# Attention heads and the tokens' routing in four groups of four heads, on one core

## The diff under test

A tile of 128 rows is now four heads (32 channels) of four batches. Four groups of four heads (two tiles each) are complete at four points of the loop over heads. Within the loop TensorE transposes the next group's `ctx` and queries, starts a group's residual sum and logits (`begin`), and adds its attention (`add_attention`, with the router's weights as extra columns of the same matmuls, so that the separate logit matmuls over `oT` are gone). DVE does the group's logits, best two and members, and statistics, in `beside(h)` ahead of head h; ScalarE keeps the new `x` and normalises rows. The first statistics of `x` are in two parts, and loads are of single tiles. `kx` and `qx` hold two groups. After the loop only the last group's share of all this is left. The row masks (`at_row`) are made by DVE alone, in bf16, where GpSimd made 6 of 16; block and row numbers come by float rounding and not by integer shifts; the count of filled rows is a matmul group of its own behind the indices. Loads of weights move from the ScalarE queue to the SyncE queue; three weight buffers have memory of their own. The second half of the output stores goes to the ScalarE queue.

```diff
+        at_row = kx[:].rearrange("p s m h c -> p (s m h c)").bitcast(BF16)[:, 0:NT * P].rearrange(
+            "p (n k) -> p n k", n=NT)
+        w_pay = qx[:].rearrange("p s m h c -> p (s m h c)").bitcast(BF16)[:, 0:NT * 3 * NBLK].rearrange(
+            "p (n g k) -> p n g k", n=NT, g=3)
+        payload = C[:].rearrange("p b l -> p (b l)")[:, 4 * F:].bitcast(BF16)[:, 0:NT * 3 * NBLK].rearrange(
...
+            for g in range(NG):
+                for sems, dst, src in ((s_x, X, x), (s_ctx, C, ctx)):
+                    for n in (2 * g, 2 * g + 1):
+                        sp.dma_start(dst[:, n, :], tile_rows(src, n)).then_inc(sems[g], 16)
...
+            split_after = {5: 0, 7: 1, 9: 2, 11: 3, 13: 4, 15: 5}
+            pool.wait_ge(s_kT, 1)
...
-            pool.wait_ge(s_row, 1)
-            for n in range(ROW_DVE, NT):
-                nc.gpsimd.tensor_scalar(at_row[:, n, :], iota_r[:], row_i[:, n:n + 1], None,
-                                        ALU.is_equal).then_inc(s_row1, 1)
...
+            def evacuate_k(g):
+                act.wait_ge(s_ctr, g + 1)
+                if g >= 2:
+                    act.wait_ge(s_kv, HG * (g - 1) - 1)
+                evacuate(nc.scalar.copy, kx[:, g % 2], TB[:, 0, :], 0).then_inc(s_kT, 1)
+            def evacuate_q(g):
+                act.wait_ge(s_qtr, g + 1)
+                if g >= 2:
+                    act.wait_ge(s_qkv, HG * (g - 1))
+                evacuate(nc.scalar.copy, qx[:, g % 2], TB[:, 1, :], LEAD).then_inc(s_qx, 1)
+                nc.scalar.copy(qT[:, g], TB[:, 1, :].rearrange("p (q c) -> p q c", c=P)).then_inc(s_qT, 1)
+            def keep_x1(g):
+                act.wait_ge(s_logit, g + 1)
+                nc.scalar.copy(X[:, PAIR[g], :], X1_ps[g]).then_inc(s_kept, 1)
...
+            take_root(0)
+            evacuate_k(0)
+            evacuate_q(0)
+            evacuate_k(1)
+            wrap(1)
+            take_root(1)
+            wrap(2, 3)
+            evacuate_q(1)
+            wrap(4, 5)
             split_hi(0)
+            wrap(6)
+            evacuate_k(2)
+            wrap(7)
             split_hi(1)
+            evacuate_q(2)
+            wrap(8, 9)
+            keep_x1(0)
+            split_hi(2)
+            wrap(10)
+            evacuate_k(3)
+            wrap(11)
+            split_hi(3)
+            evacuate_q(3)
+            wrap(12, 13)
+            keep_x1(1)
+            split_hi(4)
+            wrap(14)
+            take_root(2)
+            wrap(15)
+            split_hi(5)
+            normalise(0, slice(0, 4))
+            split_hi(6)
+            keep_x1(2)
+            take_root(3)
+            normalise(1, PAIR[2])
+            split_hi(7)
+            keep_x1(3)
+            take_root(4)
+            normalise(2, PAIR[3])
...
+            query(PAIR[0])
+            for g in range(1, NG):
+                dve.wait_ge(s_x[g], 2 * 16)
+                n = statistics(PAIR[g])
+            dve.wait_ge(s_kT, 1)
+            first = mark(products(nc.vector, 0, 0))
+            settle(n)
+            n = aggregate(slice(2, B), 0)
+            settle(first)
+            wrap_products(nc.vector.tensor_copy, 0).then_inc(s_kv0, 1)
+            settle(n)
+            variance(slice(2, B), 0)
+            for n in reciprocal_root(slice(2, B), 0, 1):
+                settle(n)
+            step(tt(std[:], var[0][:], rstd[0][:], ALU.mult))
+            query(PAIR[1])
...
+            def group_logits(g):
+                dve.wait_ge(s_back, g + 1)
+                dve.wait_ge(s_qlog, g + 1)
+                step(tt(logits[:, PAIR[g], :], o_route_ps[g][0], q_logits[:, PAIR[g], :], ALU.add))
+                tt(logits[:, PAIR[g], :], o_route_ps[g][1], logits[:, PAIR[g], :], ALU.add).then_inc(s_logit, 1)
+                dve.wait_ge(s_logit, g + 1)
+                for b in (2 * g, 2 * g + 1):
+                    last = nc.vector.max(top[:, b, :], logits[:, b, :])
+                return mark(last)
+            def group_members(g):
+                for b in (2 * g, 2 * g + 1):
+                    last = nc.vector.max_index(top_e[:, b, :], top[:, b, :], logits[:, b, :])
+                step(last)
+                step(tt(chosen[:, :, PAIR[g], :], iota_e[:, PAIR[g], :].unsqueeze(1).to_broadcast([P, K, 2, E]),
+                        top_e[:, PAIR[g], 0:K].rearrange("p b k -> p k b").unsqueeze(3).to_broadcast([P, K, 2, E]),
+                        ALU.is_equal))
+                tt(member[:, PAIR[g], :], chosen[:, 0, PAIR[g]], chosen[:, 1, PAIR[g]], ALU.add).then_inc(s_member, 1)
+            def new_statistics(g):
+                dve.wait_ge(s_kept, g + 1)
+                return statistics(PAIR[g])
+            def beside(h):
+                if h == 1:
+                    nc.vector.tensor_copy(fw[:, E:CW], flip).then_inc(s_fw, 1)
+                    query(PAIR[2])
+                if h == 2:
+                    query(PAIR[3])
+                if h == 3:
+                    query_logits(0)
+                if h in (8, 12):
+                    query_logits(h // HG - 1)
+                if h == 14:
+                    query_logits(3)
+                if h in (6, 10, 14):
+                    if h == 6:
+                        dve.wait_ge(s_const, 15)
+                    settle(group_logits(h // HG - 1))
+                    group_members(h // HG - 1)
+                if h == 15:
+                    shifts(slice(0, 4))
+                if h in (7, 11, 15):
+                    pending[0] = new_statistics(h // HG - 1)
+                if h == 12:
+                    settle(pending[0])
+                    pending[0] = aggregate(slice(0, 4), 1)
+                if h == 13:
+                    settle(pending[0])
+                    variance(slice(0, 4), 1)
+                if h == 14:
+                    for n in reciprocal_root(slice(0, 4), 1, 2):
+                        settle(n)
+            pending = [0]
+            for h in range(H):
+                beside(h)
+                weighted(h)
+                if h:
+                    summed(h - 1)
+            settle(pending[0])
+            n = aggregate(PAIR[2], 1)
             summed(H - 1)
+            settle(n)
+            variance(PAIR[2], 1)
+            for n in reciprocal_root(PAIR[2], 1, 3):
+                settle(n)
+            shifts(PAIR[2])
+            settle(group_logits(3))
+            group_members(3)
+            settle(new_statistics(3))
+            settle(aggregate(PAIR[3], 1))
+            variance(PAIR[3], 1)
+            ln_chain = reciprocal_root(PAIR[3], 1, 4)
...
+            nc.vector.tensor_scalar(payload[:, :, 0, :], at_blk, part[:, 0:1], None, ALU.mult).then_inc(s_pay, 1)
+            tt(payload[:, :, 1, :], at_blk, tile_at[:], ALU.mult).then_inc(s_pay, 1)
+            for n in range(NT):
+                nc.vector.tensor_scalar(at_row[:, n, :], iota_rb[:], slot_row[:, n:n + 1], None,
+                                        ALU.is_equal).then_inc(s_row0, 1)
...
+            def begin(g):
+                pe.wait_ge(s_qT, g + 1)
+                if g in (1, 2):
+                    pe.wait_ge(s_kept, g)
+                if g == 3:
+                    pe.wait_ge(s_kT, NG)
+                for b in range(2):
                     for t in range(LT):
+                        nc.tensor.matmul(q_route_ps[g][:, b, :], qT[:, g, 2 * t + b, :], wr_c[:, t, :],
+                                         start=t == 0, stop=t == LT - 1)
+                for b in range(2):
+                    at = (2 * g + b) * (L + E)
+                    last = nc.tensor.matmul(X1_bank[g][:, b, 0:2 * CW], ident[:], x_pad[:, at:at + 2 * CW],
+                                            start=True, stop=False)
+                last.then_inc(s_route, 1)
+            def add_attention(g):
+                pe.wait_ge(s_head, HG * (g + 1))
+                pe.wait_ge(s_qlog, g + 1)
+                for b in range(2):
+                    for t in range(LT):
+                        last = nc.tensor.matmul(X1_bank[g][:, b, t * CW:(t + 1) * CW], oT[:, g, 2 * t + b, :],
+                                                fw[:, t * CW:(t + 1) * CW], start=False, stop=t == LT - 1)
+                last.then_inc(s_back, 1)
+            transpose_c(0)
+            pe.wait_ge(s_wrc, 1)
+            transpose_q(0)
+            transpose_c(1)
+            convolve(0, 1)
+            pe.wait_ge(s_pads, 1)
+            begin(0)
+            convolve(2)
+            transpose_q(1)
+            convolve(3)
+            transpose_c(2)
+            transpose_q(2)
+            convolve(4, 5)
+            pe.wait_ge(s_fw, 1)
+            add_attention(0)
+            convolve(6, 7)
+            begin(1)
+            transpose_c(3)
+            transpose_q(3)
+            convolve(8, 9)
+            add_attention(1)
+            convolve(10, 11)
+            begin(2)
+            convolve(12)
+            begin(3)
+            convolve(13)
+            add_attention(2)
```

(159 more changed lines are left out.)

372 lines of the change are left out of this document (144 added, 228 removed).

## The program it belongs to

```python
def xattn(k, v, q, ssm_kernel, D, head_dim):          # k = v = ctx, q = layernorm(x)
    kv = jnp.einsum('bhil,bhjl->bijhl', k_, v_)       # 8 x 8 products of a head's channels
    y = irfft(rfft(kv) * rfft(ssm_kernel))[..., :L]   # causal convolution over positions
    out = y + kv * D[None, None, None, :, None]
    out = jnp.einsum('bijhl,bhil->bjhl', out, q_)
x = x + xattn(ctx, ctx, layernorm(x), ...)
def ffn(x):                                           # on layernorm(x); rows are (batch, channel)
    probs = softmax(x @ Wr); topk_w, topk_idx = top_k(probs, 2)
    for i in range(8):
        output += w_i * ((silu(x @ Wg[i]) * (x @ Wu[i])) @ Wd[i])
x = x + ffn(layernorm(x))
```

## The kernel as it stood

| what | before |
|---|---|
| median of three runs | 165.67 us (165.58 to 169.85) |
| profiled execution | 165.65 us, its span 163.8 us |
| first convolution starts | 15.16 us |
| the last head's `weighted` starts on DVE | 59.63 us |
| first operation on the ranks (`more`) | 71.37 us |
| list of the rows of each block (`src_tok`) starts | 80.56 us |
| first gather (GpSimd) | 81.65 us |
| busy: PE / DVE / POOL / ACT | 131.6 / 98.7 / 101.4 / 67.8 us |

### One profiled run, no edit

The page is one execution under the profiler, slowest core; times in us unless marked ns, Lnnn a source line. Parts: engine busy times, 40 slices in busy tenths (PEclk is TensorE's granted clock), DMA queues, the critical chain, the costliest instruction groups (busy, mean ns, idle before and its releaser), DMA issues.

```text
span 163.8 us, 2752 instructions
## 1 busy us (share of the span) xinstructions
PE 131.6 (80%) x733; PEld 95.1 (58%) x734; DVE 98.7 (60%) x251; ACT 67.8 (41%) x154; POOL 101.4 (62%) x97
## 2 busy tenths in 40 slices
PE   3977999999999999701769999999999999990000
PEld 1264575654545779601317889888898888870000
DVE  0879796697988965898472444344444544420364
ACT  3079760145514430519301455555565555540000
POOL 7109699959999994009476447777777774254000
PEclk9999999999999999995585999999999999999555
DMA  4949721598555600006024213332332432111895
GB/s 144 347 115 217 246 64 36 153 275 279 158 175 181 189 7 0 0 0 224 34 66 102 79 47 93 111 120 81 111 96 96 109 95 84 64 58 74 223 348 198
DMA packets 17945, 20.88 MB, mean 127 GB/s; under 512 B 2096, under 2 KB 16464, under 8 KB 17936
## 3 DMA queue, kind: packets, MB, share of 16 engines
q1 hardware_dynamic: 10464, 9.96, 20.2%
q0 software_dynamic: 2208, 6.03, 11.8%
q10 hardware_dynamic: 5264, 4.77, 9.3%
HBM read 15.62 MB, written 5.14 MB: 127 GB/s over the span
## 4 chain that ended last, share of the span: by engine, by line
PE 69%; DMA 10%; DVE 10%; POOL 5%; issue 2%; SPq 1%; ACT 1%; ACTq 1%; POOLq 0%; DVEq 0%
PE Z L826 7%; PE Z L828 7%; PE Z L827 7%; PE x_banks L932 7%; PE x_banks L931 7%; PE x_banks L930 7%; DMA wr_sb<-in_L_ffn_Wr 4%; PE Z L930 3%; PE x_banks L944 3%; PE Z L931 3%; PE Z L932 3%; DMA oT<-choice_rows 3%; POOL kx L406 3%; PE Z L965 3%; PE x_banks L870 3%; PE Z L834 2%
## 5 line engine op out<-in xcount | busy, mean ns | idle before, releaser
L429 POOL DMA_INDIRECT choice_rows<-terms,dst_row x23 | 22.6, 984 | 14.4 <-ACT terms L529 9.5
L411 POOL DMA_INDIRECT terms<-xn_rows,src_tok x23 | 22.6, 985 | 10.2 <-PE x_banks L944 5.6
L391 POOL TENSOR_TENSOR w_lo<-raw_q,w_hi 128x1536 fp32r<-128x1536 f32 x8 | 27.5, 3450 | 1.1 <-ACT w_hi L458 1.1
L554 DVE TENSOR_TENSOR terms<-Z,qx 128x640 f32<-128x640 f32 (+1 forms) x32 | 20.5, 690 | 7.6 <-PE Z L828 7.6
L554 DVE TENSOR_TENSOR C<-x_banks,C 128x256 f32<-128x256 f32 x23 | 9.8, 424 | 19.3 <-ACT C L515 19.3
L930 PE MATMUL x_banks<-w_hi,xh 128*128 x46 | 20.1, 437 | 0.0
L557 DVE TENSOR_REDUCE oT<-terms 128x128 f32<-128x1024 f32 x16 | 19.3, 1208 | 0.0
L932 PE MATMUL x_banks<-w_hi,xl 128*128 x46 | 18.6, 404 | 0.0
L931 PE MATMUL x_banks<-w_lo,xh 128*128 x46 | 18.4, 401 | 0.0
L554 DVE TENSOR_TENSOR xl<-x_banks,xh 128x256 fp32r<-128x256 f32 x23 | 9.7, 424 | 14.0 <-ACT xh L509 14.0
L515 ACT ACTIVATE C<-x_banks 128x256 f32<-128x256 f32 x23 | 8.8, 384 | 19.6 <-PE x_banks L932 19.6
(11 more groups left out here) (157 smaller groups left out, 275.3 us busy)
## 6 DMA issues: line engine op xcount, KB each, us to landing
toep<-kpad SPq DMA_DIRECT2D x16, 128.0 KB, 3.2
raw_q<-in_L_ffn_Wg ACTq DMA_DIRECT2D x6, 256.0 KB, 3.3
raw_q<-in_L_ffn_Wu ACTq DMA_DIRECT2D x6, 256.0 KB, 4.1
raw_q<-in_L_ffn_Wd ACTq DMA_DIRECT2D x6, 256.0 KB, 4.2
X<-in_x SPq DMA_DIRECT2D x2, 512.0 KB, 4.4
C<-in_ctx SPq DMA_DIRECT2D x2, 512.0 KB, 6.5
xn_rows<-raw_q SPq DMA_DIRECT2D x3, 256.0 KB, 2.4
C<-choice_rows SPq DMA_DIRECT2D x3, 256.0 KB, 4.0
```

The source lines that it names most:

```text
L391: nc.gpsimd.tensor_tensor(w_lo[:, e, :], w_raw[:, s, :], w_hi_f[:, e, :], ALU.subtract).then_inc(s_lo, 1)
L411: pool.indirect_dma_start(rows[:, k % 4, :], None, xn_d, bass.IndirectOffsetOnAxis(ap=src_tok[:, k:k + 1], axis=0)).then_inc(s_gath[k % 4] ...
L429: pool.indirect_dma_start(y_d, bass.IndirectOffsetOnAxis(ap=dst_row[:, n:n + 1], axis=0), ys[:, n % 4, :], None).then_inc(s_scat[n % 4], 16)
L554: return nc.vector.tensor_tensor(dst, a, b, op)
```

## Timing with the edit

Run time went up by 10.8%.

The changed kernel takes 183.57 us in the median of four runs (183.11 to 183.95). Its ratio to the kernel before is 1.108, 95% interval 1.103 to 1.113: slower by 10.8%. The profiled execution took 183.34 us, its span is 181.5 us, 17.7 more than before.

| stage | before | after | difference |
|---|---|---|---|
| up to the first head's multiply on DVE | 17.75 | 19.32 | +1.6 |
| from there to the last head's multiply | 41.88 | 61.74 | +19.9 |
| from there to the start of `src_tok` | 20.93 | 17.27 | -3.7 |
| from there to the end of the span | 83.24 | 83.17 | -0.1 |

What follows compares the result with a forecast made beforehand. The prediction took TensorE to bound the heads, busy for all 44.00 us of the window. Its terms, minus 6, minus 2, plus 5, plus 4, were summed to about plus 0.7: 166.4 us, range 161 to 171.

Steps and rivals of the forecast that it cites:

- The wait ahead of the last head: Ahead of head 15 DVE waits for the third group's kept rows while ScalarE does other work: about 4 us more.
- A second wait of the same kind: ScalarE's order also delays the last group's statistics, 3 us; with TensorE stalled once per group, 171 us; slower by over 2%: 0.27.
- More work in the heads: In the loop over heads, added work makes DVE as full as TensorE; last head's multiply some 5 us later.
- The tail: From the last head's multiply to the block lists: row masks on DVE, shorter chain, one group left; some 6 us less.
- The start: Lead-in before the heads: only group 0 has to be loaded, transposed and normalised first; 2 us less.

## Looking back

### Why the prediction was wrong

It forecast 166.4 us and no change; the kernel takes 183.57 us, 10.8% more. The main cause is the order of ScalarE's queue: moving only that order took the time from 183.57 to 174.41 us, 9.2 us, more than half of the 17.7 us by which the span grew. Of these, 7.1 us belong to a step that the prediction put at nothing. Below, "the heads" is the time from the first head's multiply on DVE to the last head's, and "the tail" the time from there to the list of the rows of each block.

- **Missing: GpSimd and ScalarE wait for one another.** The prediction read GpSimd's 38.94 busy us of 44 and gave it no term; its sum for the heads holds DVE, TensorE and one wait. For each expert, ScalarE casts the high part of the weights and GpSimd then forms the low part, between the products that it makes for the heads; ScalarE wraps each product by a short copy. In both kernels a low part stands right behind a product in GpSimd's queue. Before, its cast stood in ScalarE's queue behind the wrap of an earlier product; the change put it behind the wrap of that very product. Two heads then take 8.0 us where they took 5.8: 2.47 of products, 3.45 of the low part, 1.9 to 2.4 of waiting. Casting the high parts one step earlier, with every engine's work unchanged, brought 183.57 down to 176.49 us and GpSimd's waits for them in the heads from 17.3 to 2.0 us. Some 2.7 of the 7.1 us gained are TensorE's clock: in the changed kernel it stood idle for 4.8 us and then took 5.36 us, at a granted clock of 0.50, for what takes 2.7 us at 1.00.
- **The wait ahead of the last head was right in size, wrong in worth.** DVE was to stand still for about 4 us there, until ScalarE had copied the third group's new rows; 3.98 were measured. Copying these rows first, with nothing else changed, moved the last head's multiply 3.6 us forward and the kernel only from 183.57 to 182.07 us. Two small DVE operations of the routing then ran into low parts on GpSimd and took 2.85 and 3.26 us, where they otherwise take about 0.2. With both changes of order the kernel took 174.41 us. A second wait of the same kind, 3 us ahead of the last group's statistics, was named as the way to 171 us; it measured 0.53 us.
- **More work in the heads: forecast +5 us because DVE is full, mis-sized and for the wrong reason.** With both changes of order (casts earlier, new rows first) the heads still took 50.4 us against 41.9 before, 8.5 more. DVE was then busy for 39.66 of 40 us, as predicted, but about 7 us of it were operations held up by GpSimd. With GpSimd's low parts left out as well, DVE was busy for only 34.40 of 40 us, and the heads still took 49.6 us, 7.7 more than before. There TensorE was busy for 46.8 us of the heads, where it had been busy for all of the 41.9. Counted from start to start in the trace, it took in five groups of four transposes (0.44 us each, 2.2 in all; the prediction had 24 transposes, and 20 fall in the heads), three updates of the residual sum (about 1.0 us each) for one of 1.75, and four starts of it of 1.0 us for four of 0.86; some 0.6 us more is a first pass that began at the low clock. In the other 2.8 us of the heads TensorE was idle, 2.2 of them at their end: it had convolved the last head at 66.6 us, and DVE came to that head's multiply only at 68.96. A chain of small DVE operations for the third group, from its logits to the root of its variances, had put off the multiply of the head before by 2.2 us. What moving that chain would give back, no run shows.
- **The tail was right where nothing held it up.** Forecast was 6 us less. In the changed kernel it is 3.7 less (17.27 against 20.93), and with the low parts out of its way it measured 14.94 us, 6.0 less. Of the missing 2.3 us, 1.8 are a two-element operation held up by a low part on GpSimd (1.93 us instead of 0.16) and 0.5 the wait for the last group's rows. Before, all low parts were done at 63.3 us, ahead of the routing; now the last two fall into it.
- **The start: forecast 2 us earlier, measured 1.6 later.** Sixteen loads of single tiles are issued one behind the other on one queue, 0.65 us each, and the filter's loads stand behind them, from 11.20 us on. TensorE starts the first head at 14.51 us instead of 15.16, but after 3.8 idle us it has a granted clock of 0.52, near the lower of its two levels (1.2 of 2.4 GHz), and the head takes 4.8 us instead of 2.4. An attempt to load the filter sooner, by taking part of the loads to ScalarE's queue, gave 175.02 against 174.41 us, with the wait moved to the queries, so what the start is worth stays open.

The sum has a slip of its own: its terms, minus 6, minus 2, plus 5 and plus 4, make plus 1 and not plus 0.7.

With both orders changed and the low parts left out the kernel took 168.29 us, 1.014 times the time of before (1.009 to 1.019). In that kernel the start is 1.6 us later and the heads are 7.7 us longer, and the tail is 6.0 us shorter. So even without the waits on ScalarE's order and on GpSimd, what moved into the heads cost more than the tail gave back.

### What to carry to other kernels

When work is moved into a loop, write down each in-order queue as a list, and check for every item which other queue its input comes from: an item that one engine needs now must not stand behind an item that waits for that same engine. Sums of busy time do not show it; the sign of it in a profile is that no engine is full and two of them wait for each other in turn. Then look at what runs on GpSimd at the new place of each DVE operation, and not only at whether DVE has time.

### What the hardware showed

DVE operations of two kinds did not run beside a GpSimd operation. With the high parts of the weights cast earlier and the groups' new rows copied first on ScalarE, a `tensor_tensor` with both inputs in SBUF (128x64) took 3.26 us where it took 0.23 otherwise, and a `tensor_scalar` of two elements per partition took 2.85 us instead of 0.16; each ended within 0.1 us of the `tensor_tensor` of 3.43 us by which GpSimd forms a low part of the weights. With GpSimd's operation cut down from 1536 to 16 columns, all these operations were at their usual time. The profile counts the time that such an operation is held up as busy: DVE showed 39.66 of 40 us with GpSimd's whole operations and 34.40 with the short ones. The head's multiply, which reads the convolution from PSUM (1.29 us), and the sums (1.21 us) kept their times beside GpSimd in all runs. The Trainium skill, SBUF — State Buffer, section "SBUF: two separate sides", describes such a lock: DVE and GpSimd share a pair of ports, which one instruction holds alone until it ends, on DVE's side one with two inputs in SBUF or in a two-port mode. The traces agree with that for the operation with two inputs; in which mode the two-element one runs, they do not show. What it costs depends on where the operation falls: the same 128x16 `member` took 0.17, 1.16 and 3.33 us.

After 4.7 idle us between the eighth and the ninth head of the changed kernel TensorE's granted clock was 0.50 for the next 5.6 us. The router matmuls and the residual's start took 3.65 us, 44.34 to 47.99, where at full clock they take 1.8.
